# Layer norm and feed forward as one static stage, and sliding attention in blocks of 32 queries

**Trace summary.** How to read it: one execution, slowest core, us unless ns; L and a number is a source line. 1 busy time by engine, 2 the same in 40 slices (tenths; PEclk the granted TensorE clock), 3 DMA queues, 4 the chain that set the end, 5 groups by cost and what they waited for, 6 DMA issues and landing times. The chain is left out here.

```text
span 2913.2 us, 69931 instructions
## 1 busy us (share of the span) xinstructions
PE 2350.7 (81%) x24628; PEld 1733.1 (59%) x24628; DVE 1902.1 (65%) x4462; ACT 1545.0 (53%) x4232; POOL 1188.5 (41%) x1252
## 2 busy tenths in 40 slices
PE   3999698999759999999699968999875182896265
PEld 1777485777547777777477747677575051554243
DVE  5787537876455555555678744778545972797782
ACT  3888536887336666666588843888543010322111
POOL 2777206776012333332477711777400064110046
PEclk9999899999889999999899979999986586898577
DMA  2111101111101111111211110111003023001012
GB/s 78 35 35 32 52 1 31 35 34 28 45 12 35 35 35 34 32 34 31 59 32 35 32 44 6 33 35 35 20 0 114 0 36 52 2 2 41 18 25 34
DMA packets 77548, 95.47 MB, mean 33 GB/s; under 512 B 13360, under 2 KB 47280, under 8 KB 76464
## 3 DMA queue, kind: packets, MB, share of 16 engines
q1 hardware_dynamic: 65968, 82.91, 11.3%
q0 software_dynamic: 11264, 8.40, 2.2%
HBM read 27.57 MB, written 12.58 MB: 14 GB/s over the span
## 5 line engine op out<-in xcount | busy, mean ns | idle before, releaser
L635 POOL TENSOR_TENSOR t<-t 128x256 f32<-128x256 f32 x256 | 180.5, 727 | 416.4 <-DVE t L546 416.4
L950 POOL TENSOR_TENSOR qk<-t 128x512 f32<-128x512 f32 x128 | 162.1, 1287 | 401.8 <-issue 347.5
L649 POOL TENSOR_TENSOR t<-qn,comb 128x512 f32<-128x512 f32 x256 | 321.8, 1279 | 0.0
L503 ACT ACTIVATE prob<-psS,negmax 128x128 f32<-128x128 f32 x1024 | 278.6, 391 | 0.1
L555 DVE COPY kRs<-psS 128x512 f32<-128x512 f32 x128 | 88.6, 692 | 211.5 <-PE psS L361 211.5
L1748 POOL DMA_INDIRECT xg<-yd,idx x64 | 63.4, 990 | 324.9 <-DVE idx L1884 307.2
L546 DVE TENSOR_TENSOR t<-psF,comb 128x512 f32<-128x512 f32 x256 | 174.0, 680 | 20.2 <-PE psF L338 13.6
L635 POOL TENSOR_TENSOR qk<-t 128x256 f32<-128x256 f32 x256 | 183.1, 738 | 0.0
L510 ACT COPY probT<-psPO 128x512 f32<-128x512 f32 x256 | 148.7, 582 | 63.4 <-PE psPO L390 62.3
L563 DVE TENSOR_REDUCE ss<-sq 128x8 f32<-128x512 f32 x256 | 172.9, 675 | 9.5 <-ACT sq L463 9.5
L1028 POOL COPY ybuf<-H 128x256 f32 (+1 forms) x64 | 25.4, 400 | 370.9 <-PE psPO L1040 188.5
(11 more groups left out here) (300 smaller groups left out, 6593.5 us busy)
## 6 DMA issues: line engine op xcount, KB each, us to landing
VA<-V SPq DMA_DIRECT2D x384, 130.0 KB, 2.4
comb<-in_rope_a SPq DMA_DIRECT2D x4, 1024.0 KB, 6.4
yd<-Z SPq DMA_DIRECT2D x2, 2048.0 KB, 9.0
WA<-in_wqkv SPq DMA_DIRECT2D x4, 768.0 KB, 4.4
E<-in_ew SPq DMA_DIRECT2D x2, 1024.0 KB, 7.3
acc<-X SPq DMA_DIRECT2D x1, 2048.0 KB, 15.9
out_x<-X SPq DMA_DIRECT2D x1, 2048.0 KB, 17.1
W<-in_w SPq DMA_DIRECT2D x4, 384.0 KB, 6.5
```

The lines of the kernel that those rows point to most:

```text
L503: last = nc.scalar.activation(prob[:, q, s, :], psS[:, q, s * P:(s + 1) * P], ACT.Exp, bias=negmax[:, q, s:s + 1])
L635: return nc.gpsimd.tensor_tensor(out[:, a, :, 32 * h:32 * h + 32], x[:, a, :, 32 * h:32 * h + 32], y[:, a, :, 32 - 32 * h:64 - 32 * h], AL ...
L649: last = nc.gpsimd.tensor_tensor(out[:, 1], qn[:, 1], comb[:, u % TPB, x, 1].unsqueeze(1) .to_broadcast([P, HG, HD]), ALU.mult)
L950: last = nc.gpsimd.tensor_tensor(qk2[:, u % 2, :, :, 32 * h:32 * h + 32], t1[:, :, :, 32 * h:32 * h + 32], t2[:, :, :, 32 - 32 * h:64 - 32 ...
```

**Starting point.**

| | before |
|---|---|
| time, median of 3 runs | 2910.06 us (2908.26 to 2917.85) |
| profiled execution | 2915.01 us, span 2913.2 us |
| TensorE matmul busy | 2350.7 us (81%) |
| VectorE busy | 1902.1 us (65%) |
| ScalarE busy | 1545.0 us (53%) |
| GpSimd busy | 1188.5 us (41%) |

**Reference program.**

```python
x = x + 0.5 * ffn(layernorm(x))       # windowed: two layers, below
x = x + attn(layernorm(x))            # sliding
x = x + 0.5 * ffn(layernorm(x))       # windowed again
...
def ffn layer(x):                     # one of two layers
    x = x + local_attention(shift_token(x)) @ wo
    h = shift_token(x)
    h = (h - mean) / sqrt(var + 1e-05) * lg + lb
    a, g = split(h @ w1 + b1, 2)      # 341 columns each
    return x + (a * gelu(g)) @ w2 + b2
...
def attn(x):                          # 16 heads of 64, window_size = 32
    attn = einsum('bhqd,bhkd->bhqk', q, k) * scale
    mask = (q_pos >= k_pos) & (q_pos - k_pos <= window_size)
    attn = softmax(where(mask, attn, NEG))
    return einsum('bhqk,bhkd->bhqd', attn, v) @ w_out.T
```

**Modification.** In sliding attention a block has 32 queries and 64 keys. Scores, mask and values are done by tiles of 64 rows and 32 columns of TensorE, twice as many instructions with half the columns or half the rows, and the probabilities of both groups of heads of a unit share one tile, so that four transposes and one copy do for what took eight and two. Eight DMAs per unit (two before) lay the shifted values out. The order of each engine's steps is another: scores, values and transposes no longer follow one another on TensorE, and the product with the output weights of a unit comes one unit later.

In the feed forward the layer norm's statistics and scaling go into the same stage, eight tiles ahead at first and then beside the products; the root is a power on GpSimd. The loop is written out. The copy to ybuf goes, and half of the result is added to X inside the stage of the second layer.

```diff
@@ -744,51 +719,48 @@
                     def scores(u):
                         after(pe, "qT", u)
                         after(pe, "kT", u)
-                        k0 = P * (u // 2 % KRING)
+                        k0 = BQ - SQ + P * (u // 2 % KRING)
                         for q in range(2):
-                            for blk in range(2):
-                                r, z = blk * BQ, q * HD
+                            z = q * HD
+                            for blk in range(P // SQ):
+                                r = blk * SQ
                                 first = 1 if u // 2 % TPB == 0 and blk == 0 else 0
-                                nc.tensor.matmul(psS[r:r + BQ, q, :].rearrange("p (s n) -> p s n", n=P), idb[z:z + HD, z:z + HD],
-                                                 masks[z:z + HD, first, :].unsqueeze(1).to_broadcast([HD, 4, P]),
+                                nc.tensor.matmul(psS[r:r + SQ, q, 0:4 * HD].rearrange("p (s n) -> p s n", n=HD),
+                                                 idb[z:z + HD, z:z + SQ],
+                                                 masks[z:z + HD, first, :].unsqueeze(1).to_broadcast([HD, 4, HD]),
                                                  start=True, stop=False, skip_group_check=True, tile_position=(z, r))
                         for s in range(4):
                             for q in range(2):
-                                for blk in range(2):
-                                    r, z = blk * BQ, q * HD
-                                    last = nc.tensor.matmul(psS[r:r + BQ, q, s * P:(s + 1) * P], qT[z:z + HD, s, r:r + BQ],
-                                                            kRs[z:z + HD, u % 2, s, k0 + r:k0 + r + P], start=False, stop=True,
+                                z = q * HD
+                                for blk in range(P // SQ):
+                                    r = blk * SQ
+                                    last = nc.tensor.matmul(psS[r:r + SQ, q, s * HD:(s + 1) * HD], qT[z:z + HD, s, r:r + SQ],
+                                                            kRs[z:z + HD, u % 2, s, k0 + r:k0 + r + HD], start=False, stop=True,
                                                             skip_group_check=True, tile_position=(z, r))
                         last.then_inc(W["scores"], 1)
 
-                    def p0_turn(u):
+                    def p_turn(u):
                         after(pe, "exp0", u)
+                        after(pe, "exp1", u)
                         after_tile(pe, "h_act", (u + 3) // 2)
                         for s in range(4):
-                            last = nc.tensor.transpose(psP[:, 0, s * P:(s + 1) * P], prob[:, 0, s, :], idt[:])
+                            last = nc.tensor.transpose(psP[:, 0, s * P:(s + 1) * P],
+                                                       pr[:, s].rearrange("p q n -> p (q n)"), idt[:])
                         last.then_inc(W["p0_turn"], 1)
-
-                    def p1_turn(u):
-                        after(pe, "exp1", u)
-                        after(pe, "oT", u - 1)
-                        for s in range(4):
-                            last = nc.tensor.transpose(psP[:, 1, s * P:(s + 1) * P], prob[:, 1, s, :], idt[:])
-                        last.then_inc(W["p1_turn"], 1)
 
                     def values(u):
                         after(pe, "pT0", u)
-                        after(pe, "pT1", u)
                         after(pe, "v", u)
-                        pe.wait_ge(W["va"], landed(u))
+                        pe.wait_ge(W[f"vw{u % 2}"], landed(u))
                         after(pe, "res", u - 1)
-                        for q in range(2):
-                            for s in range(4):
-                                for blk in range(2):
-                                    r = blk * BQ
-                                    v = V if blk else VA
-                                    last = nc.tensor.matmul(psPO[r:r + BQ, 1 + q, s * (HD + 1):(s + 1) * (HD + 1)],
-                                                            probT[:, q, s, r:r + BQ], v[:, u % VRING, 2 * s + q, :],
-                                                            start=True, stop=True, tile_position=(0, r))
+                        for s in range(4):
+                            for q in range(2):
+                                z = q * HD
+                                for blk in range(P // SQ):
+                                    r = blk * SQ
+                                    last = nc.tensor.matmul(psPO[r:r + SQ, 1 + q, s * (HD + 1):(s + 1) * (HD + 1)],
+                                                            probT[z:z + HD, 0, s, r:r + SQ], keyed(u, q, blk)[z:z + HD, s, :],
+                                                            start=True, stop=True, tile_position=(z, r))
                         last.then_inc(W["values"], 1)
 
                     def o_turn(u):
@@ -806,25 +778,24 @@
                         last.then_inc(W["y_mm"], 1)
 
                     for i in turns:
+                        if inside(i):
+                            scores(i)
+                        if inside(i + 3) and (i + 3) % 2 == 0:
+                            h_turn(i + 3)
+                        if inside(i - 2):
+                            y_mm(i - 2)
+                        if inside(i + 2):
+                            qk_mm(i + 2)
+                            v_mm(i + 2)
                         if inside(i - 1):
                             values(i - 1)
-                        if inside(i):
-                            scores(i)
-                        if inside(i - 1):
-                            o_turn(i - 1)
-                        if inside(i + 3) and (i + 3) % 2 == 0:
-                            h_turn(i + 3)
-                        if inside(i + 2):
-                            v_mm(i + 2)
-                            qk_mm(i + 2)
-                        if inside(i - 1):
-                            y_mm(i - 1)
-                        if inside(i):
-                            p0_turn(i)
-                            p1_turn(i)
                         if inside(i + 1):
                             qk_turn(i + 1, 1, "k_turn", "exp1")
                             qk_turn(i + 1, 0, "q_turn", "exp0")
+                        if inside(i):
+                            p_turn(i)
+                        if inside(i - 1):
+                            o_turn(i - 1)
...
@@ -866,33 +838,32 @@
 
                     def exps(u, q):
                         after(act, f"max{q}", u)
-                        after(act, f"p{q}_turn", u - 1)
+                        after(act, "p0_turn", u - 1)
                         for s in range(4):
-                            last = nc.scalar.activation(prob[:, q, s, :], psS[:, q, s * P:(s + 1) * P], ACT.Exp,
+                            last = nc.scalar.activation(pr[:, s, q, :], psS[:, q, s * HD:(s + 1) * HD], ACT.Exp,
                                                         bias=negmax[:, q, s:s + 1])
                         last.then_inc(W[f"exp{q}"], 1)
 
-                    def pT_copy(u, q):
-                        after(act, f"p{q}_turn", u)
+                    def pT_copy(u):
+                        after(act, "p0_turn", u)
                         after(act, "values", u - 1)
-                        nc.scalar.copy(probT[:, q].rearrange("p s n -> p (s n)"), psP[:, q, :]).then_inc(W[f"pT{q}"], 1)
+                        nc.scalar.copy(probT[:, 0].rearrange("p s n -> p (s n)"), psP[:, 0, :]).then_inc(W["pT0"], 1)
 
                     for i in turns:
-                        if inside(i):
-                            kT_copy(i)
-                            qT_copy(i)
                         if inside(i + 3) and (i + 3) % 2 == 0:
                             h_copy(i + 3)
-                        if inside(i - 1):
-                            oT_copy(i - 1)
                         if inside(i):
                             exps(i, 1)
                             exps(i, 0)
                         if inside(i + 2):
                             v_copy(i + 2)
+                        if inside(i + 1):
+                            kT_copy(i + 1)
+                            qT_copy(i + 1)
                         if inside(i):
-                            pT_copy(i, 0)
-                            pT_copy(i, 1)
+                            pT_copy(i)
+                        if inside(i - 1):
+                            oT_copy(i - 1)
 
                 @block.vector
                 def _(dve):
...
@@ -918,7 +889,7 @@
                     def neg_max(u, q):
                         after(dve, "scores", u)
                         after(dve, f"exp{q}", u - 1)
-                        nc.vector.tensor_reduce(negmax[:, q, :], psS[:, q, :].rearrange("p (s n) -> p s n", n=P), AX.X, ALU.max,
```

(229 more changed lines are left out.)

104 lines of the change are left out of this document (27 added, 77 removed).

**Predicted.** TensorE was taken to bound sliding attention and, once the layer norm stops delaying it, the feed forward. About 55 us from sliding attention and 65 us from the feed forward, 120 off 2910, gave 2790 us, 8 times in 10 between 2740 and 2865.

**Effect.** Run time went down by 4.2%.

The changed kernel takes 2789.51 us (median of 4 runs, 2787.0 to 2794.15) against 2911.0 us before, a ratio of 0.9582 with a 95% interval of 0.9565 to 0.9598. The profiled span fell from 2913.2 to 2787.3 us.

| stage | before, us | after, us |
|---|---|---|
| sliding attention | 537.3 | 482.5 |
| end of shift to start of the next stage, layer 1 | 92.6 | 77.5 |
| the same, layer 2 (with the halving) | 97.0 | 78.5 |
| the same, layer 3 | 93.2 | 79.1 |
| the same, layer 4 (with the halving) | 97.4 | 77.7 |

A forecast was written before the change was run, and what follows sets the result against it.

The forecast's parts named there:

- Four transposes of the probabilities less: Sliding attention, TensorE: four of a unit's transposes go, saving 0.44 us per unit.
- Scores and values halve by columns: Sliding attention, TensorE: scores and values take 2.4 us, halving saves up to 1.2 us; 0.4 us taken as instruction count doubles.
- the way to the other side: Sliding attention: small matmuls keep their price, 2 us more per unit; feed forward stalls; near 3000 us, chance of slower 0.04.
- The new order leaves about a unit for each dependency: Sliding attention, order of steps: about one unit is left for each dependency, so no new wait is charged.
- 0.85 us per unit forecast: Sliding attention: sum of savings per unit, times 64 units about 55 us.
- The norm's start: Feed forward: TensorE waits 19.0 us for the layer norm; eight tiles first save 14 us per layer, 56 us over four.
- the halvings with their stage starts: Feed forward: two halvings of X, 4.43 us each, move inside; with their stage starts 10 us saved.
- The statistics did fit beside TensorE's products: Feed forward: the statistics remaining after the first eight tiles were to fit into VectorE's idle time; no separate size given.
- The unit of 8.1 us: Sliding attention: TensorE busy 514.08 of 517.50 us, so each of 64 units lasts 8.1 us.

The follow-up runs named there:

- the new dependencies: Changed kernel, 32-query blocks and y two units after its scores kept, TensorE's steps turned so values come right before the next unit's scores: 2798.77 us, ratio 0.9618.

**Why the prediction was right, and where it was not.**

The prediction was 2790 us (2740 to 2865) and the kernel took 2789.5. The main cause of the gain is that TensorE's path got shorter in two places. In sliding attention each of 64 units takes 7.34 us in place of 8.17, 54.8 us of stage time; in the feed forwards TensorE starts earlier, by 13.7 us in the second layer, because the norm of eight tiles (5.3 us from the first statistics to the first transposes) does in place of that of all 32 and a copy (19.0 us), and the four stages with the two halvings of the result are 67.5 us shorter. With the feed forward's part alone the kernel took 2844.0 us; with everything but the joining of the norm 2840.9 us.

- *Four transposes of the probabilities less, 0.44 us per unit.* Measured 0.43.
- *Scores and values halve by columns, but twice as many instructions; I take 0.4 of at most 1.2 us.* Mis-sized, to the good side: values, mask and scores saved 0.60 us. The 64 records of values, with their weight loads, take 0.79 us, 12.4 ns each, where 32 took 1.10 us before, 34 ns each. So the way to the other side (each small product at its old price, 2 us more per unit) did not happen. But the time did not halve with the columns either; values and scores now take about the same 0.8 us for the same count of records, which suggests, and does not show, that the count of instructions has begun to set it. The Trainium skill, on the page TensorEngine Tiling (Array Packing), section Instruction Overhead, puts about 60 cycles on each matmul, however few its columns. By that, an estimate of 25 ns at the upper clock, the 32 float32 products of the source (two records each in the trace) would take 0.8 us one after the other, and the values took 0.79 us here. But the measurements don't bear it out as a price for each product on such tiles: the eight products of the mask took 0.12 us, 15 ns each, and the same values took 0.70 us, 22 ns per product, in a run with the new dependencies that put them right ahead of the scores.
- *The new order leaves about a unit for each dependency; no new wait.* No wait came, but the order has a price: the steps beside small products (the product with the output weights, v, and the transposes of o) take 0.21 us more per unit. With the blocks of before in the new order the unit grew by 0.19 us and the kernel took 2860.6 us, against 2844.0 in the old order. This and the last point cancel: 0.85 us per unit forecast, 0.83 measured. That the sum came out so near is luck in these two terms.
- *The step that failed unseen is the reading of the blocks as the cause on their own.* The forecast gave the order of the steps no part in the gain. With 32-query blocks in the old order the kernel took 2836.0 us, 8 us less than with 64-query blocks, and 46 us more than in the new order. There values, mask and scores follow one another, 272 of TensorE's records in 1.8 us. In about every third unit the scores then stop for about 1.3 us with no semaphore to wait for (20 times, 26.5 us), and go on 1.2 to 1.5 us after a 16384-byte packet has landed on the DMA queue that the profile marks "instruction"; the transposes of o wait 14.7 us more for a normalisation that the shorter scores no longer cover. Block size and order gain only together: 8 us and minus 17 us apart, 54 us as a pair.
- *The norm's start, 14 us per layer; the halvings with their stage starts, 10 us.* Measured 13.7 us at the start of the second layer, and 9.1 us more in the two layers with a halving than in the two without. But not all of the 13.7 us is the norm: with the norm put back as a stage of its own, 16.6 us pass to the first transposes, so 11.2 us come from the norm and 2.5 us from the clearing and the copy that stood behind it, which the forecast had counted in without naming them. The statistics did fit beside TensorE's products: its pairs of tiles kept a period of 4.15 us.
- *Two slips in the forecast's arithmetic.* The unit of 8.1 us is a stretch of 517.5 us over 64, but that stretch leaves out the stage's ends; the starts of neighbouring units lie 8.17 us apart. And four times 14 us and 10 us are 66 us, not 65. Neither changes the account.

That the pauses are late instructions is shown by where they end and by what brings them. With small blocks in the old order all 21 pauses of the stage (one more than in the 26.5 us) end 1.2 to 1.5 us after a packet of the instruction queue has landed, and each ends 1024 instructions and four packets after the one before, so at the first instruction of a packet of 256. And they appear with values next to scores (26.5 us in the old order, 15.7 us in the scores with the new dependencies), shrink to 7.9 us with one v between, and all but vanish (0.2 us) where the two stand apart, with the same number of TensorE's records. Why the resumption takes 1.2 to 1.5 us more is open, and so is what sets the time at which a packet is sent for.

**What to carry to other kernels.**

Where a change makes a full engine's instructions smaller and more numerous, look at how many stand in a row: here a stretch of 272 records in 1.8 us used up instructions faster than they were loaded, TensorE stopped for want of them, and the timeline said "issue" there. Put longer work between such stretches, and check that each consumer still has time to be covered. A norm that needs only its own tile can start, as here, with the first eight of 32 tiles ahead of a full engine and go on beside it.

**What the runs showed of the hardware.**

- TensorE paused 20 times for 26.5 us with nothing to wait for, when 272 of its records stood in a row; 85 packets of 16384 bytes served 21312 records in that stage, and also in the changed kernel, which paused once, for 0.2 us. Each pause ended 1.2 to 1.5 us after a packet had landed, and 1024 of TensorE's instructions, four packets, after the pause before.
- 64 records of products (64 rows, 32 columns of weights, 65 columns, float32) on eight tiles took 0.79 us with their weight loads, 12.4 ns each; nine in ten of their starts lie 6 to 17 ns apart.
- Each of three steps of large products took 0.05 to 0.10 us longer where the order put it beside small products, with 32-query and with 64-query blocks.
- A power of 128x8 elements on GpSimd took 1.67 us, an addition of the same size 0.24 us.
